# Recurrent block and quantized feed-forward on eight cores: signs of the last quarter of w2 kept in HBM from one reading, third-pass sums closed in SBUF

### What does this kernel compute?

```python
def activation_quant(x):
    scale = 127.0 / clip(max(abs(x), axis=-1), 1e-5)
    return clip(round(x * scale), -128, 127) / scale
def weight_quant(w):
    return sign(w) * mean(abs(w))
def bit_linear(x, w, b, dim_in):
    x_q = activation_quant(simple_rms_norm(x, dim_in))
    return einsum('bsd,od->bso', x_q, weight_quant(w)) + b

def ffn(x, w1, b1, w2, b2):          # w1: 8192x2048, w2: 2048x8192, float32
    h = gelu(bit_linear(x, w1, b1, 2048))
    return bit_linear(h, w2, b2, 8192)

xn = layernorm(x)
s = attn(xn, Wx, Wg, bg, Wo, A, Dp)  # gated recurrence, 4x2048x2048 out
g = silu(ffn(xn, w1, b1, w2, b2))
return x + s * g
```

### What was edited?

All 64 blocks of w2 are now read once, by SyncE's queue, during the first three passes: after every third block comes one of the last quarter, of which VectorE takes the absolute sum and ScalarE the signs. These signs go to a new HBM tensor (`sg_hbm`, bfloat16, 0.5 MiB a block) and come back in the fourth pass, by the GpSimd queue, straight into `sg2`. The sums of pass 2 are evicted to `zb8` as before but are not stored and loaded again: their outputs are closed in `zb8`. The places for `s` and for `x` are seven each (four each before, with eight and four others for the last pass) and lie in the SBUF of the w2 blocks, which is free once all 64 blocks are through. The closing loads begin when the stores of passes 0 and 1, the stores of signs, the 48th sign block and the 64th absolute sum are done; before, they began when the stores of pass 2 were done. An output is stored four loads behind, not three.

```diff
...
+    sg_hbm = dram("sgsc", [16, 128, 2048], BF16, "Internal")
...
     ORDER2 = []
-    for q in range(64):
-        ORDER2.append((q, True, q < 48))
-        if 16 <= q < 48 and q % 2:
-            ORDER2.append((48 + (q - 16) // 2, False, True))
-    SIGNS2 = [sum(s for _, s, _ in ORDER2[:i + 1]) for i in range(len(ORDER2))]
-    SUMS2 = [sum(a for _, _, a in ORDER2[:i + 1]) for i in range(len(ORDER2))]
-    PLACE2 = {q: i for i, (q, sign, _) in enumerate(ORDER2) if sign}
-    LAST_SUM = max(i for i in range(len(ORDER2)) if ORDER2[i][2])
-
-    def sums_upto(q):
-
-        return [i for i in range(PLACE2[q] + 1) if ORDER2[i][2]]
+    for q in range(48):
+        ORDER2.append(q)
+        if q % 3 == 2:
+            ORDER2.append(48 + (q - 2) // 3)
+    PLACE2 = {q: i for i, q in enumerate(ORDER2)}
+    SIGNS2 = [sum(q < 48 for q in ORDER2[:i + 1]) for i in range(64)]
+    KEPT2 = [sum(q >= 48 for q in ORDER2[:i + 1]) for i in range(64)]
...
+        sgk = [sb(f"sgk{i}", (110 + 4 * i) * KB, 2048, BF16) for i in range(2)]
+
         zb = [sb(f"zb{i}", at * KB, 512, F32) for i, at in enumerate((110, 112, 114, 116, 122, 124))]
-        sin = [sb(f"sin{i}", (126 + 2 * i) * KB, 512, F32) for i in range(4)]
-        xin = [sb(f"xin{i}", (134 + 2 * i) * KB, 512, F32) for i in range(4)]
-        sin8 = [sb(f"sin8_{i}", (6 + 2 * i) * KB, 512, F32) for i in range(8)]
-        xin8 = [sb(f"xin8_{i}", (22 + 2 * i) * KB, 512, F32) for i in range(4)]
+        sin = [sb(f"sin{i}", at * KB, 512, F32) for i, at in enumerate((6, 8, 10, 12, 14, 16, 2))]
+        xin = [sb(f"xin{i}", at * KB, 512, F32) for i, at in enumerate((18, 20, 22, 24, 26, 28, 4))]
...
         def w2_ready(i):
-
-            first = PLACE2[48]
-            if i < first:
-                return w2_in[i % 3], 16 * (i // 3 + 1)
-            return w2p_in[i % 3], 16 * ((i - first) // 3 + 1)
-
-        def s_place(v):
-            return sin[v % 4] if v < 24 else sin8[v - 24]
-
-        def x_place(v):
-            return xin[v % 4] if v < 24 else xin8[v - 24] if v < 28 else xin[v - 28]
-
-        def s_ready(v):
-            return (s_in[v % 4], 16 * (v // 4 + 1)) if v < 24 else (s8_in[v - 24], 16)
-
-        def x_ready(v):
-            return (xf_in[v % 4], 16 * (v // 4 + 1)) if v < 24 else (x8_in[v - 24], 16)
+            return w2_in[i % 3], 16 * (i // 3 + 1)
+
+        def z_turn(v):
+
+            return v if v < 16 else v - 8
+
+        def z_place(v):
+            return zb8[v - 16] if 16 <= v < 24 else zb[z_turn(v) % 6]
...
                 if v == 0:
                     for i in range(8):
-                        e.wait_ge(S2_out[i], 16 * 3)
-                if db < 3:
+                        e.wait_ge(S2_out[i], 16 * 2)
+                    for i in range(2):
+                        e.wait_ge(sgk_out[i], 16 * 8)
+                    e.wait_ge(sgn2, 48)
+                    e.wait_ge(abs2, 64)
+                if v < 16:
                     if v >= 6:
                         e.wait_ge(o_out[v % 6], 16 * (v // 6))
                     e.dma_start(out=zb[v % 6][:], in_=S2_hbm[v]).then_inc(z_in[v % 6], 16)
-                    if v >= 4:
-                        e.wait_ge(ms_done, v - 3)
-                elif v == 24:
-                    e.wait_ge(sgn2, 64)
-                e.dma_start(out=s_place(v)[:], in_=s_hbm[v]).then_inc(s_ready(v)[0], 16)
-                if 4 <= v < 24:
-                    e.wait_ge(ax_done, v - 3)
-                if v == 28:
-                    e.wait_ge(ax_done, 24)
-                e.dma_start(out=x_place(v)[:],
+                if v >= 7:
+                    e.wait_ge(ms_done, v - 6)
+                e.dma_start(out=sin[v % 7][:], in_=s_hbm[v]).then_inc(s_in[v % 7], 16)
+                if v >= 7:
+                    e.wait_ge(ax_done, v - 6)
+                e.dma_start(out=xin[v % 7][:],
                             in_=x_hbm[TOWN + t * 128:TOWN + (t + 1) * 128, db * 512:(db + 1) * 512]
-                            ).then_inc(x_ready(v)[0], 16)
+                            ).then_inc(xf_in[v % 7], 16)
...
-            for i in range(PLACE2[48]):
+                            in_=z_place(v)[:]).then_inc(o8_out if 16 <= v < 24 else o_out[z_turn(v) % 6], 16)
+
+            for i in range(64):
                 if i >= 3:
                     e.wait_ge(sgn2, SIGNS2[i - 3])
-                    e.wait_ge(abs2, SUMS2[i - 3])
-                e.dma_start(out=w2f[i % 3][:], in_=w2_hbm[ORDER2[i][0]]).then_inc(w2_in[i % 3], 16)
+                    e.wait_ge(abs2, i - 2)
+                    if KEPT2[i - 3]:
+                        e.wait_ge(sgk_set, KEPT2[i - 3])
+                e.dma_start(out=w2f[i % 3][:], in_=w2_hbm[ORDER2[i]]).then_inc(w2_in[i % 3], 16)
...
-            for v in range(32):
+            for v in range(28):
                 final_loads(v)
-                if v >= 3:
-                    store_out(v - 3)
-            for v in range(29, 32):
+                if v >= 4:
+                    store_out(v - 4)
+            for v in range(28, 31):
+                final_loads(v)
+            store_out(24)
+            final_loads(31)
+            for v in range(25, 32):
                 store_out(v)
             for b in range(6):
...
+            def keep_signs(m):
+
+                i = PLACE2[48 + m]
+                e.wait_ge(*w2_ready(i))
+                if m >= 2:
+                    e.wait_ge(sgk_out[m % 2], 16 * (m // 2))
+                e.activation(out=sgk[m % 2][:], in_=w2f[i % 3][:], func=AF.Sign).then_inc(sgk_set, 1)
+                e.wait_ge(sgk_set, m + 1)
+                e.dma_start(out=sg_hbm[m], in_=sgk[m % 2][:]).then_inc(sgk_out[m % 2], 16)
+
+            for db in range(3):
+                for q in range(16 * db + 3 if db else 2, min(48, 16 * db + 19)):
                     i = PLACE2[q]
                     e.wait_ge(*w2_ready(i))
                     if q < 4:
...
                     else:
                         e.wait_ge(f2_done, 8 * (q - 3))
                     e.activation(out=sg2[q % 4][:], in_=w2f[i % 3][:], func=AF.Sign).then_inc(sgn2, 1)
-                    if q >= 53:
-                        for v in (2 * (q - 53), 2 * (q - 53) + 1):
-                            silu(v)
-                if db < 3:
-                    for t in range(1, 8, 2):
-                        v = 8 * db + t
-                        e.wait_ge(f2_done, f2_tile_end(db, t))
-                        if v >= 8:
-                            e.wait_ge(S2_out[v % 8], 16 * (v // 8))
-                        else:
-                            for i in range(2):
-                                e.wait_ge(s_out[i], 16 * 11)
-                        e.activation(out=zb8[v % 8][:], in_=bank(t), func=AF.Copy).then_inc(ev2_act, 1)
-            for v in range(22, 32):
-                silu(v)
+                    if q % 3 == 2:
+                        keep_signs((q - 2) // 3)
+                for t in range(1, 8, 2):
+                    v = 8 * db + t
+                    e.wait_ge(f2_done, f2_tile_end(db, t))
+                    if v >= 8:
+                        e.wait_ge(S2_out[v % 8], 16 * (v // 8))
+                    else:
+                        for i in range(2):
+                            e.wait_ge(s_out[i], 16 * 11)
+                    e.activation(out=zb8[v % 8][:], in_=bank(t), func=AF.Copy).then_inc(ev2_act, 1)
+            for v in range(32):
+                e.wait_ge(fz_done, v + 1)
+                e.activation(out=z_place(v)[:], in_=z_place(v)[:], func=AF.Silu).then_inc(si_done, 1)
...
             for db in range(3):
-                for i in sums_upto(16 * db + 18)[done:]:
-                    q = ORDER2[i][0]
+                for i in range(done, PLACE2[16 * db + 18] + 1 if db < 2 else 64):
+                    q = ORDER2[i]
...
+                if db < 2:
                     e.wait_ge(z_in[v % 6], 16 * (v // 6 + 1))
-                    src = zb[v % 6][:]
+                    acc = zb[v % 6][:]
+                elif db == 2:
+                    e.wait_ge((ev2_dve, ev2_act)[t % 2], 8 + t // 2 + 1)
+                    acc = zb8[t][:]
                 else:
                     e.wait_ge(f2_done, f2_tile_end(3, t))
-                    e.wait_ge(o_out[v % 6], 16 * (v // 6))
-                    src = bank(t)
-                e.scalar_tensor_tensor(out=zb[v % 6][:], in0=src, scalar=a1col[:, 16 + t:17 + t],
+                    e.wait_ge(o_out[z_turn(v) % 6], 16 * (z_turn(v) // 6))
+                    acc = bank(t)
+                e.scalar_tensor_tensor(out=z_place(v)[:], in0=acc, scalar=a1col[:, 16 + t:17 + t],
...
+            def signs_ready(q):
+                if q < 48:
+                    return sgn2, q + 1
+                return sgk_in[q % 4], 16 * ((q - 48) // 4 + 1)
+
             for q in range(60):
-                e.wait_ge(sgn2, q + 1)
+                e.wait_ge(*signs_ready(q))
...
-            def w2_load(i):
-                e.wait_ge(sgn2, SIGNS2[i - 3])
```

(65 more changed lines are left out.)

### Where does the old version spend its time?

How to read it: one execution, slowest core, us unless ns; L and a number is a source line. 1 busy time by engine, 2 the same in 40 slices (tenths; PEclk the granted TensorE clock), 3 DMA queues, 4 the chain that set the end, 5 groups by cost and what they waited for, 6 DMA issues and landing times.

```text
span 1555.3 us, 20035 instructions; the slowest of 8 cores (1543.5 to 1555.3 us)
## 1 busy us (share of the span) xinstructions
PE 1346.5 (87%) x6978; PEld 650.2 (42%) x6978; DVE 997.6 (64%) x886; ACT 855.0 (55%) x746; POOL 73.5 (5%) x112
## 2 busy tenths in 40 slices
PE   2799899999999999997999878239999999999706
PEld 1344454443333333342448766224444444444302
DVE  6852557269999999936888655785335455402335
ACT  5642446269999989826657675893232232223231
POOL 1110001000000000001100010000010010010000
PEclk9899999999999999998999998559999999999958
DMA  9966567346655556489658675446457676579998
GB/s 307 332 221 204 209 214 271 98 147 205 209 186 203 194 187 213 122 203 189 170 143 196 171 167 159 135 177 230 152 184 283 221 266 247 216 193 307 286 247 253
DMA packets 109810, 323.40 MB, mean 208 GB/s; under 512 B 9600, under 2 KB 34176, under 8 KB 86480
## 3 DMA queue, kind: packets, MB, share of 16 engines
q1 hardware_dynamic: 56496, 224.41, 43.9%
q0 software_dynamic: 25280, 55.65, 15.5%
q10 hardware_dynamic: 27936, 42.07, 7.4%
HBM read 283.56 MB, written 56.62 MB: 219 GB/s over the span
## 4 chain that ended last, share of the span: by engine, by line
PE 50%; DMA 15%; issue 14%; DVE 10%; ACT 8%; SPq 2%; ACTq 1%; POOL 0%; DVEq 0%; POOLq 0%
PE pm L1188 21%; PE pm L1017 12%; DMA zb<-S2sc 6%; PE pm L1101 5%; DVE d L821 4%; PE pm L1086 3%; DMA row<-S1sc 2%; PE pm L1167 2%; PE pm L1064 2%; DMA w1f<-w1blk 1%; PE pm L1125 1%; DMA WoB<-Wo 1%; DMA S1sc<-ev 1%; DVE d L829 1%; DVE ev L721 1%
## 5 line engine op out<-in xcount | busy, mean ns | idle before, releaser
L1188 PE MATMUL pm<-sg,k2T 128*128 128x512 bf16 x2048 | 447.6, 382 | 45.3 <-ACT sg L688 43.9
L1017 PE MATMUL pm<-sl,k1T 128*128 128x512 bf16 x2048 | 465.1, 383 | 17.6 <-ACT k1T L519 17.6
L1188 PEld LDWEIGHTS pm<-sg,k2T 128*128 128x128 bf16 x2048 | 201.3, 98 | 291.2 <-issue 53.3
L1017 PEld LDWEIGHTS pm<-sl,k1T 128*128 128x128 bf16 x2048 | 195.4, 99 | 284.5 <-issue 68.8
L688 ACT ACTIVATE sg<-w2f 128x2048 bf16<-128x2048 f32 x62 | 118.2, 1907 | 237.0 <-PE pm L1188 223.3
L952 DVE TENSOR_REDUCE aw<-w2f 128x1 f32<-128x2048 f32 x64 | 145.7, 2285 | 141.7 <-DMA w2f<-w2blk 141.7
L466 ACT ACTIVATE sl<-w1f 128x2048 bf16<-128x2048 f32 x64 | 121.6, 1900 | 16.6 <-DMA w1f<-w1blk 9.4
L1167 PE MATMUL pm<-WoB,yfB 128*128 128x256 bf16 x1024 | 119.3, 280 | 12.3 <-DMA WoB<-Wo 9.2
L1101 PE MATMUL pm<-xnT_ow,WgB 128*128 128x512 bf16 x512 | 116.2, 385 | 1.2 <-DVE yfB L935 1.2
L1167 PEld LDWEIGHTS pm<-WoB,yfB 128*128 128x128 bf16 x1024 | 102.5, 101 | 27.5 <-issue 13.2
L714 DVE TENSOR_REDUCE aw<-w1f 128x1 f32<-128x2048 f32 x48 | 108.7, 2265 | 0.1
(11 more groups left out here) (110 smaller groups left out, 1252.9 us busy)
## 6 DMA issues: line engine op xcount, KB each, us to landing
w1f<-w1blk SPq DMA_DIRECT2D x80, 1024.0 KB, 5.5
w2f<-w2blk SPq DMA_DIRECT2D x64, 1024.0 KB, 6.0
S1sc<-ev ACTq DMA_DIRECT2D x128, 256.0 KB, 3.5
row<-S1sc SPq DMA_DIRECT2D x32, 1024.0 KB, 8.0
w2f<-w2blk POOLq DMA_DIRECT2D x16, 1024.0 KB, 10.3
xt<-x_sh POOLq DMA_DIRECT2D x8, 1024.0 KB, 6.4
WgB<-Wg POOLq DMA_DIRECT2D x16, 512.0 KB, 6.5
WoB<-Wo POOLq DMA_DIRECT2D x8, 1024.0 KB, 17.1
```

The costliest lines, as they stand in the source:

```text
L1017: m = e.matmul(bank(n % 4), k1T[:, k * TOWN + t * 128:k * TOWN + (t + 1) * 128], sl_of(ib)[:, k * 512:(k + 1) * 512], start=(k == 0), stop ...
L1188: m = e.matmul(bank(t), k2T[t][:, ic * 128:(ic + 1) * 128], sg2[q % 4][:, c * 512:(c + 1) * 512], start=(ic == 0), stop=(ic == 63))
```

### What were the times without the change?

| | value |
|---|---|
| time, median of 3 runs | 1562.19 us |
| time of the profiled execution | 1556.84 us |
| its span on the slowest core (5) | 1555.3 us; the other cores 1543.5 to 1554.4 us |
| busy: TensorE, VectorE, ScalarE, GpSimd | 1346.5 us (87%), 997.6 us (64%), 855.0 us (55%), 73.5 us (5%) |
| granted TensorE clock, mean of the core | 0.942 |
| chain that ended last, by engine | TensorE 50%, DMA 15%, issue 14%, VectorE 10%, ScalarE 8% |
| second layer's matmuls (L1188) | 2048, 447.6 us busy, 45.3 us idle before them, 43.9 of it for ScalarE's signs |
| one sign block (L688); one absolute sum (L952) | 1.907 us on ScalarE; 2.285 us on VectorE |
| one closing: scale and b2 (L994), silu (L678), times s (L977), plus x (L982) | 0.751, 0.630, 0.685, 0.684 us |

### What was expected?

DMA engines bound the stretch after 1379 us: about 31 of 47.8 MB stay, lasting to 1494 to 1502 us (TensorE 1489); 5 to 8 us of closing end the span near 1505, 50 us earlier, so 1562 becomes 1512 us, range 1502 to 1531.

### Faster or slower?

The edit saved 2.4% of the run time.

The changed kernel takes 1524.92 us (median of 4 runs, 1523.98 to 1527.7). The ratio to the kernel before is 0.9761, with a 95% interval of 0.9741 to 0.9781: 37 us faster. The profiled execution's span is 1524.1 us on its slowest core, 4.

The account below looks back on a forecast made before the run.

Parts of the forecast that it names:

- Nothing is paid in the first three passes: Second layer's first three passes: one more reading and half a MiB of writing per three blocks cost no time.
- already ran unstarved on more: Third pass before the change: TensorE was said to run unstarved on more traffic, at a DMA share of 0.71.
- TensorE fed by half-size signs: Fourth pass: signs of half a MiB keep ahead of TensorE, as a 1 MiB block landed in 11 us.
- Traffic left: Stretch after the third pass: of 47.8 MB about 31 stay, lasting 114 to 122 us.
- 5 MB of closing inputs arrive ahead: Closing loads: about 5 MB of inputs arrive before 1379 us and so leave the stretch behind the third pass.
- The forecast's rate: DMA engines after the third pass: the remaining bytes move at 253 to 272 GB/s.
- The end of the third pass: Put at 1379 us, with TensorE running without a gap at the full clock until then.
- TensorE's own bound: Fourth pass: 512 matmuls take 110 us at the full clock, so TensorE ends at 1489 us.
- The first closing input comes 27 us after its issue: Kernel before, after the third pass: this delay was given as a sign that the DMA engines are the limit.
- 47.8 MB at 272 GB/s fill the whole stretch: Kernel before, the 176 us after the third pass: this was given as showing the DMA engines are the limit.
- both bounds: Fourth pass: remaining transfers last to about 1494 to 1502 us, TensorE's matmuls to 1489 us.
- The slower side: Fourth pass: signs behind small closing transfers starve TensorE, 110 us become 220, time about 1610 us; slower has chance 0.03.

### Why was the prediction right in direction and range, and 13 us too hopeful?

**Main cause.** After the third pass the DMA engines of this kernel are busy almost without a gap (before the change a share of 0.87 to 0.99 in every 20 us from 1380 to 1520 us), and the change takes transfers out of exactly that stretch: from the same point of the layer to the end one core moved 47.83 MB before and 35.46 MB after. From the last eviction of the third pass to the end it took 169.6 us before and 132.4 us after (means of the cores), 37.2 us less, which is all but 0.2 us of the gain in this layer. That bytes set the length is not shown by dividing bytes by the mean rate, since that rate is itself bytes over length; what supports it is putting bytes back: with the third pass's sums (4.2 MB) sent through HBM again the stretch grew by 16.4 us, as 4.2 MB at 253 GB/s would (11 us by the ratio). The stores and loads put back also add steps to the order of the closings, and no run parts these from the bytes. With only the signs and the deeper places for `s` and `x` kept, and sums and start of the loads as before the change, the kernel took 0.9854 of the time before (0.978 to 0.9928), against 0.9761 for the whole change, and the mean span of the cores was 18.5 us shorter than before. So of the 37 us about half are the w2 quarter read once and fetched at half size (with the deeper places, which no run takes apart from it), 11 to 16 us are the sums closed in place, and 3 to 11 us the earlier closing loads.

**Nothing is paid in the first three passes: right.** The second layer's first three passes took 333.1 us before and 333.0 us after, with 16 more sign blocks made by ScalarE, their stores, and one more w2 block for each three. TensorE's granted clock was 1.00 and the DMA share rose from 0.71 to 0.74 in 1280 to 1330 us. The forecast leaned on a third pass that "already ran unstarved on more"; worked out from the two orders of loads it was the same: 1.5 MiB for each block multiplied, before (one more reading for every two blocks) and after (one more reading and half a MiB of writing for every three).

**TensorE fed by half-size signs: right for all blocks but the last.** The forecast expected half-size signs to keep ahead because a block of 1 MiB landed in 11 us. Up to block 59 that held: a load of signs landed in 8.0 us (median), and three blocks of multiplying, 20 us, lie between its issue and its use. Yet the last four blocks are multiplied row tile by row tile, so TensorE needs the signs of all four, 60 to 63, before it begins. Block 63 goes to the place of block 59 (four places, `q % 4`), so its transfer is asked for only when block 59 is done, and has no lead at all. TensorE stood 8.8 to 12.7 us on every core, 12.6 on the slowest; with only the last two blocks multiplied by row tile the stand fell to 0 to 4.1 us. Before, the same place was filled by a ScalarE instruction of 1.9 us; the change put a whole transfer there. After TensorE stood from 1474 us the granted clock fell too:

```profile
1478.00:1482.00 4.00, 0.00 (x0) 0.00 (x0) 1.96 (x3) 0.63 (x1) 0.00 (x0) 0.50 1.00 332
1482.00:1487.00 5.00, 0.09 (x1) 0.12 (x2) 1.96 (x3) 0.63 (x1) 0.00 (x0) 0.50 0.94 228
1487.00:1490.00 3.00, 3.00 (x8) 1.05 (x8) 1.96 (x3) 0.63 (x1) 0.00 (x0) 0.50 0.97 322
1490.00:1493.00 3.00, 3.00 (x13) 1.15 (x12) 2.16 (x4) 0.49 (x1) 0.00 (x0) 0.77 0.91 281
1493.00:1496.00 3.00, 3.00 (x16) 1.35 (x15) 2.23 (x4) 0.77 (x2) 0.00 (x0) 1.00 1.03 326
```

These are windows of the slowest core of the changed kernel (busy us and instructions of TensorE's matmuls, its weight loads, VectorE, ScalarE and GpSimd; then granted clock, DMA share, GB/s). The clock is at its lower level, 0.50 or 1.2 GHz, until 1490 us: 8 matmuls in 3 us, where 16 go once it is back at 1.00. The sum for TensorE closes with this: 333 us for three passes and 110 for the fourth are 443, the mean stand of 10.2 makes 453, and its last matmul started 455.8 us after the first (mean of the cores), the matmuls at the lower clock included.

**Traffic left: too small by 4.5 MB or more.** The forecast had 31 MB behind the end of the third pass; there were 35.46 MB (36.98 from 1380 us on). The step that failed is "5 MB of closing inputs arrive ahead". The first closing load went out at 1370.3 us, 17 us ahead of that point, with five outputs' inputs in all, but up to 1387 us its queue moved only 2.23 MB; the sums' loads took 12.4 us, the `s` loads 15.2 us and the `x` loads 17.4 us to land, beside signs on the GpSimd queue. By the Trainium skill ("DMA: Bandwidth & Descriptors", section "Issuing engines are not separate DMA queues") transfers issued by different engines end up on the same 16 DMA engines and interleave. The traces agree: on core 0 a 512 KB load of signs took 8.5 us (median) beside all the closing inputs, and 6.8 us with 7.8 MB of them left out, though they have queues of their own.

Nor could 5 MB have gone ahead on an idle queue. SyncE issues loads and stores in one order, and the store of output 0 stands behind the inputs of output 4: fifteen loads, 3.9 MB, are all that can go out before the first output is finished. And the first closing has to wait for the mean over w2, which goes to HBM and back in two small transfers of 16.7 and 5.7 us. On core 4 it was there at 1401.5 us, though the first output's inputs had landed by 1376.3. The waits of SyncE's queue and of VectorE (us in total, times, longest):

```profile
SPq L418 <- DVE zb L981: 24.7, 1, 24.7
...
DVE alphas L967 <- DMA al2B<-al2sc: 10.3, 1, 10.3
```

So with the first load issued 28 us earlier in the layer than before the change, the first closing began only 6.5 us earlier (342.6 against 349.1 us after the layer's first matmul, means of the cores). On cores 5 and 7 these two small transfers stand on the chain that ended last. What an earlier mean would bring was not tested.

Of the 4.5 MB some 3 are these inputs. The rest are signs: none of the thirteen half-size loads in the forecast's sum was spared, and fourteen fell behind 1387 us. The forecast's rate was near: 253 to 272 GB/s, 257 measured up to the end of the span.

**The end of the third pass: misread by 6 us.** The forecast put it at 1379 us, where the chain left TensorE for VectorE's first eviction. That is the end of the first of eight row tiles in the pass's last block. The last tile was evicted at 1384.9 us on that core. So TensorE's own bound was not 1489 us but about 1495.

**"The first closing input comes 27 us after its issue": misread.** The 27.13 us of the chain are the fourth load of sums, issued at 1396.1 us. The first was issued at 1390.2 us and landed 9.1 us later, and the first closing began at 1399.3 us. That the DMA engines were the limit stands without it: their share was 0.98 from 1396 to 1423 us. In the same way the forecast's "47.8 MB at 272 GB/s fill the whole stretch" is no evidence, since 272 GB/s is the 47.8 MB divided by the stretch.

**Two bounds, not one.** The forecast gave both bounds and took them as a check on each other. They ended close together, which kept the miss small and single repairs nearly without effect. With the last two blocks by row tile instead of the last four, the wait was gone or at most 4.1 us, TensorE was done 11 us earlier, and the stretch was 467.9 us long instead of 465.4, as the closings waited for transfers. With 7.8 MB of closing inputs left out it was 463.9 us, as TensorE still waited for block 63. With both it was 457.5 us, and the kernel took 0.9691 of the time before (0.9628 to 0.9753), where each alone took 0.9745 and 0.9736; the stretches speak for two bounds, the ratios are too wide to prove them. That the two came out late by nearly the same is luck: TensorE's last matmul started 455.8 us into the layer (mean of the cores) where the forecast's 1489 us are 438, 18 us late, and the 4.5 MB too many are 17 us at 257 GB/s. Nothing in the forecast tied one to the other, and the range of 1502 to 1531 us happened to hold both. What holds the rest up, 13.3 us behind the last matmul's start, includes a store that must free a place for one of the last closings (6.75 us in the chain); this wasn't tested by itself.

**The slower side.** The forecast put 1610 us on the case that TensorE would starve from the start of the fourth pass. It ran at the full clock up to block 59, four blocks before the end. Only with each load of signs preceded by a copy of the same size did the time go above the kernel before (ratio 1.0058).

### What carries over to other kernels?

When a compute step on a ring of buffers is replaced by a transfer, look at the last turn of the ring and at every place where the consumer asks for several buffers at once: the lead there may be nil, whatever it is on average. Where two bounds may end together, a repair of one shows little; take both away in one run before calling either harmless. Count the bytes that fall behind the point where the limit begins, and count early loads as early only by what the queue can move in that time, by how many of them stand ahead of the first store in the queue's order, and by whether the step that uses them can start. A mean rate times a length gives back the bytes it was made from; put bytes in or take them out to see whether they set the time.

### What did the hardware show that was not expected?

The store of the 128 partial sums (0.5 KB, one float32 from each partition) took 14.6 us to land before and 16.7 us after, more than any 256 KB store behind it on the same core (median 5.9 us and 7.5 us); over all cores it took 13.0 to 15.7 us before and 11.7 to 19.1 us after. The load that follows it took 5.7 us after the change, and VectorE stood 10.3 us for it before the first closing. The Trainium skill ("DMA: Bandwidth & Descriptors", section "Specifications") gives 512 B as the smallest transfer at line rate, with a read-modify-write below; the trace shows a slow store of 4-byte pieces but not by what mechanism, and no run here took it away.

A copy from HBM to HBM on the queue of the signs was dear: 16 copies of 512 KB, 8.4 MB, lengthened the stretch by 54 us, 6.5 us for each MB copied, where 4.2 MB of stores and loads cost 16.4 us, 3.9 us a MB. The copies also stood ahead of the signs that TensorE waited for, so not all of the 54 us need be the price of their bytes.
